# Attention keys and queries in two fp32r parts, four heads over the partitions, rows copied within SBUF

## The edit

Keys and queries become two fp32r parts (high, low) each. A head has 32 rows, 8 dimensions x 4 copies: high key with high query, high with low, low with high, and a fourth copy that carries bias and maxima. Four heads fill the 128 partitions, and a product reads 32 of them. The query is computed with tokens on the partitions and turned by TensorE; the keys' rows are copied from SBUF to SBUF and rounded to fp32r by GpSimd. The two own blocks of 128 tokens are put in reverse order, and the first slab's own keys are held twice, so the own-block scores go in pieces of 128 queries. Score units are one head by two key blocks, where they were two heads by one.

```diff
-SPLIT = ((0, 0), (1, 0), (2, 0), (0, 1), (1, 1), (0, 2))
-ROW_MAX = 96
-ROWS = ROW_MAX + 3
+COPIES = 4
+STAGED = 2
+FIXED = COPIES - 1
+KEYS = T + OWN
+AGAIN = SLAB
+PAIR = 2
-SLOTS = 4
+SLOTS = 3
 # SyncE
-                for k in range(3):
-                    store_part(("k0", "q"), k, scratch_kq, parts_kq)
-                for run in range(len(RUNS)):
-                    load_k(0, run, scratch_kq[:, :, 0:SLAB])
-                    load_q(len(RUNS) - 1 - run, scratch_kq[:, :, SLAB:])
...
-                for k in range(3):
-                    store_part(("k1",), k, scratch_k1, parts["k1"])
-                for run in range(len(RUNS)):
-                    load_k(1, run, scratch_k1)
+                def load_rows(s, g, copy, part, to, start, size):
+                    rows = raw_rows[copy::COPIES, g % STAGED, to:to + size]
+                    source = k_parts[part][g * JW:(g + 1) * JW, start:start + size]
+                    sp.dma_start(rows, source).then_inc(rows_s[s][g], 16)
+                def load_group(s, g):
+                    if g >= STAGED:
+                        sp.wait_ge(rows_done_s[s], g - STAGED + 1)
+                    for copy in range(FIXED):
+                        part = 0 if copy < 2 else 1
+                        sp.wait_ge((k_high_s, k_low_s)[part], s + 1)
+                        load_rows(s, g, copy, part, 0 if s == 0 else AGAIN + OWN, 0, SLAB)
+                        if s == 0:
+                            load_rows(s, g, copy, part, AGAIN, 0, OWN)
+                for g in range(NG):
+                    load_group(0, g)
+                for g in range(NG):
+                    load_group(1, g)
+                    if g < DECAYS:
+                        sp.wait_ge(tile_free_s, (g + 1) * SLABS_TILES)
+                        load_decay(g + DECAYS)
 # GpSimd
+                def split_query():
+                    q = q_all.rearrange("p (t c) -> p t c", c=COPIES)
...
+                    pool.tensor_copy(q[:, :, 0:3:2].bitcast(F32R),
+                                     q_full.unsqueeze(2).to_broadcast([P, OWN, 2])).then_inc(q_high_s, 1)
+                    pool.wait_ge(q_high_s, 1)
+                    pool.tensor_tensor(q[:, :, 1], q_full, q[:, :, 0], ALU.subtract).then_inc(q_low_s, 1)
+                def round_rows(s, g):
+                    cols = slice(0, SLAB + OWN) if s == 0 else slice(SLAB + OWN, KEYS)
...
+                    pool.wait_ge(rows_s[s][g], 16 * FIXED * (2 if s == 0 else 1))
+                    pool.tensor_copy(k_rows[:, g, cols], raw_rows[:, g % STAGED, cols]).then_inc(rows_done_s[s], 1)
-                def split_maxima(hh):
+                def split_maxima(G):
...
+                    pool.tensor_copy(high.bitcast(F32R), tops).then_inc(top_link_s, 1)
+                    pool.wait_ge(top_link_s, G + 1)
+                    pool.tensor_tensor(low, tops, high, ALU.subtract).then_inc(top_parts_s, 1)
...
+                    if n == 15:
+                        split_query()
...
+                round_rows(0, 0)
+                round_rows(0, 1)
                 inverse_deviation(norm2[1])
                 minus_mean(1)
...
+                round_rows(0, 2)
                 split_maxima(0)
-                split_maxima(1)
                 for G in range(LAST):
                     p, g = divmod(G, NG)
-                    if G + 1 < LAST:
-                        split_maxima(2 * G + 2)
                     if p == 0:
                         own_tile(g, 0)
+                        own_tile(g, 1)
                     if G == 0:
...
+                        round_rows(0, 3)
+                    elif G < NG:
+                        round_rows(1, G - 1)
+                    elif G == NG:
+                        round_rows(1, NG - 1)
                     if G + 1 < LAST:
-                        split_maxima(2 * G + 3)
+                        split_maxima(G + 1)
 # ScalarE
-                def maxima(hh):
-
-                    h = hh % (2 * NG) * 2
-                    act.wait_ge(top_turned_s, hh + 1)
-                    act.activation(q_rows[ROW_MAX:ROWS, q_cols(h, 0, 2 * OWN)], mx_ps[ROW_MAX:ROWS, 0:2 * OWN],
-                                   ACT.Copy).then_inc(top_rows_s, 1)
+                def keys_high(s):
+                    act.wait_ge(k_ps_s, s + 1)
+                    if s > 0:
+                        for g in range(NG):
+                            act.wait_ge(rows_s[0][g], 16 * FIXED * 2)
+                    act.activation(k_parts[0].bitcast(F32R), aux_ps, ACT.Identity, bias=b_k).then_inc(k_high_s, 1)
+                def maxima(G):
+
+                    act.wait_ge(top_turned_s, G + 1)
+                    act.activation(q_less_top[G % 2], mx_ps, ACT.Copy).then_inc(top_rows_s, 1)
...
                 normalise(1)
+                turned(norm2[1])
                 maxima(0)
-                turned(norm2[1])
-                exp(0)
+                keys_high(1)
 # TensorE
                 def tile(b):
...
-                    pe.matmul(tile_ps[b % 2], q_rows[0:ROW_MAX, q_cols(h, i * P, P)],
-                              k_rows[0:ROW_MAX, k_cols(h, p * SLAB, SLAB)], start=True, stop=True).then_inc(tile_s, 1)
+                    at = key_column(1, 0, i) if p == 1 else OWN if i == 0 else 0
+                    pe.matmul(tile_ps[b % 2], q_plain[rows_of_head(j), g, i * P:(i + 1) * P],
+                              k_rows[rows_of_head(j), g, at:at + SLAB], start=True, stop=True).then_inc(tile_s, 1)
                 def scores(u):
...
-                    for j in range(2):
-                        h = g * GH + 2 * pair + j
-                        ins = pe.matmul(score_ps[u % 2][:, j * OWN:(j + 1) * OWN],
-                                        k_rows[0:ROWS, k_cols(h, p * SLAB + s * P, P)],
-                                        q_rows[0:ROWS, q_cols(h, 0, OWN)], start=True, stop=True)
+                    for k in range(PAIR):
+                        s = PAIR * pair + k
+                        to = score_ps[u % 2][:, k * OWN:(k + 1) * OWN]
+                        if p == 0 and s < NI:
+                            for i in range(NI):
+                                at = key_column(p, s, i)
+                                ins = pe.matmul(to[:, i * P:(i + 1) * P], k_rows[rows, g, at:at + P],
+                                                q_less_top[G % 2][rows, i * P:(i + 1) * P], start=True, stop=True)
+                        else:
+                            at = key_column(p, s, 0)
+                            ins = pe.matmul(to, k_rows[rows, g, at:at + P], q_less_top[G % 2][rows], start=True, stop=True)
...
+                def turn_query(n):
...
+                        for half in range(2):
+                            for k in range(2 * NI):
+                                g, i = 2 * half + k // NI, k % NI
+                                ins = pe.transpose(gate_ps[half][:, k * P:(k + 1) * P], q_blocks[:, i, g], ident)
+                            ins.then_inc(q_turned_s, 1)
 # ahead of the loop
-                tile(6)
-                turn_maxima(0)
                 pe.wait_ge(v_done_s, 1)
                 turn(norm2[1])
+                tile(6)
                 tile(7)
-                scores(0)
+                keep_clock(acc_ps[1], 1)
+                pe.wait_ge(xt_s, norm2[1].nth + 1)
+                keys(1)
+                tile(8)
+                turn_maxima(0)
+                tile(9)
...
-                        if k == (4 if G == 0 else 3) and G + 1 < LAST:
-                            turn_maxima(2 * G + 2)
+                        if k == 6 and G + 1 < LAST:
+                            turn_maxima(G + 1)
...
-                        if k == 7 and G + 1 < LAST:
-                            turn_maxima(2 * G + 3)
```

More of the change, by code:

```diff
@@ L63, in slopes, with two_parts @@
     return np.array([start * start ** i for i in range(H)], np.float32)
[L66 to L73, removed]
+def two_parts(a):
+    a = np.asarray(a, np.float64)
+    m, e = np.frexp(a)
+    high = np.ldexp(np.round(m * 4096) / 4096, e)
+    return [high.astype(np.float32), (a - high).astype(np.float32)]
 def order_of(core):
@@ L79, in order_of, with key_columns, key_column @@
     own = np.arange(r * OWN, (r + 1) * OWN)
-    return np.concatenate([own, np.setdiff1d(np.arange(T), own)])
+    return np.concatenate([own.reshape(NI, P)[::-1].reshape(-1), np.setdiff1d(np.arange(T), own)])
+def key_columns(core):
+    pos = order_of(core)
+    at = np.concatenate([pos[:SLAB], pos[:OWN], pos[SLAB:]])
+    block = np.full(KEYS, NI - 1)
+    block[AGAIN:AGAIN + OWN] = 0
+    return at, block
+def key_column(p, s, i):
+    if p == 1:
+        return AGAIN + OWN + s * P
+    return (AGAIN if s < NI and i == 0 else 0) + s * P
 def positions(core):
-    bf = mybir.dt.np(BF16)
     sl = slopes().astype(np.float64)
     pos = order_of(core)
[L89 to L104, removed]
+    first = pos[:OWN].min()
+    at, block = key_columns(core)
+    mine = pos[block * P] // P
```

(156 more changed lines are left out.)

151 lines of the change are left out of this document (43 added, 108 removed).

## What the kernel has to compute

```python
x = x + 0.5 * ffn(layernorm(x))        # 16 experts, top 2, and a shared one; ffn adds its own input
# attention: 16 heads of 8 dimensions
q, k, v = split(layernorm(x) @ W_qkv + b_qkv)
bias = slopes[:, None, None] * minimum(idx[None, :] - idx[:, None], 0)
scores = einsum('bhtd,bhsd->bhts', q, k) / sqrt(8) + bias
y = einsum('bhts,bhsd->bhtd', softmax(scores), v)
x = x + y @ W_proj + b_proj
x = x + 0.5 * ffn(layernorm(x))
```

## The kernel as it stood

| | |
|---|---|
| measured, median of 3 | 188.92 us |
| the profiled execution's own time | 190.17 us |
| its span on the slowest core (core 7) | 188.4 us |
| spans of the 8 cores | 182.7 to 188.4 us |
| busy: TensorE, VectorE, ScalarE, GpSimd | 147.0, 109.0, 96.1, 78.5 us |
| TensorE busy in 76 to 90 us, granted clock | 3.58 of 14 us, 0.51 |
| TensorE busy in 110 to 130 us, granted clock | 12.41 of 20 us, 0.74 |
| TensorE busy in 130 to 146 us, granted clock | 15.24 of 16 us, 1.00 |

### Profiler output for the unedited kernel

The page is one execution under the profiler, slowest core; times in us unless marked ns, Lnnn a source line. Parts: engine busy times, 40 slices in busy tenths (PEclk is TensorE's granted clock), DMA queues, the critical chain, the costliest instruction groups (busy, mean ns, idle before and its releaser), DMA issues.

```text
span 188.4 us, 2833 instructions; the slowest of 8 cores (182.7 to 188.4 us)
## 1 busy us (share of the span) xinstructions
PE 147.0 (78%) x930; PEld 91.2 (48%) x930; DVE 109.0 (58%) x295; ACT 96.1 (51%) x187; POOL 78.5 (42%) x151
## 2 busy tenths in 40 slices
PE   1769989899999980006899990399899998889992
PEld 1649856667766650002453440144444543458781
DVE  6383838975594753004887871138887860235871
ACT  3036246337455842100378782058788899723560
POOL 8376668299395313000348546003631330020470
PEclk9965589999999997555999999559999999999999
DMA  4871122981000222320013122000000000000000
GB/s 117 238 280 75 76 78 80 222 144 74 19 0 3 84 65 75 85 62 4 2 56 112 44 71 62 20 3 0 0 5 0 0 5 0 0 3 0 0 0 28
DMA packets 8756, 10.33 MB, mean 55 GB/s; under 512 B 548, under 2 KB 7140, under 8 KB 8564
## 3 DMA queue, kind: packets, MB, share of 16 engines
q1 hardware_dynamic: 8743, 10.17, 18.9%
HBM read 9.05 MB, written 1.11 MB: 54 GB/s over the span
## 4 chain that ended last, share of the span: by engine, by line
PE 57%; DMA 13%; issue 12%; DVE 7%; ACT 4%; SPq 3%; POOL 2%; POOLq 0%; DVEq 0%; ACTq 0%
PE psum L1056 17%; PE psum L1112 7%; PE psum L1253 7%; DMA k_rows<-k_parts_dram 7%; PE psum L1231 6%; PE psum L1204 5%; DMA x<-in_x_dram 3%; PE psum L1096 3%; DMA k_parts_dram<-parts_k 2%; SPq L427 2%; PE psum L1131 2%; ACT probs L692 2%; PE psum L1216 2%; PE psum L1031 2%; DVE x_n L805 1%
## 5 line engine op out<-in xcount | busy, mean ns | idle before, releaser
L1204 PE MATMUL psum<-k_rows,q_rows 96*128 96x512 bf16 x64 | 26.0, 414 | 24.6 <-issue 15.6
L692 ACT ACTIVATE probs<-psum 128x512 f32<-128x512 f32 x64 | 35.9, 595 | 8.6 <-PE psum L1231 7.5
L400 POOL TENSOR_TENSOR hidden_low<-hidden,hidden_high 128x512 fp32r<-128x512 f32 (+3 forms) x25 | 28.3, 1135 | 22.7 <-ACT hidden_high L653 22.5
L916 DVE CUSTOM_DVE_ANT_0 silu<-psum,decay 128x512 f32<-128x512 f32 x32 | 21.0, 689 | 19.6 <-PE psum L1204 19.5
L909 DVE TENSOR_REDUCE top<-psum 128x1 f32<-128x512 f32 x32 | 21.3, 687 | 15.1 <-PE psum L1204 14.9
L1231 PE MATMUL psum<-q_rows,k_rows 99*128 99x256 bf16 x128 | 24.8, 283 | 1.5 <-ACT probs L692 1.3
L507 POOL CAST top_parts<-top 128x4 bf16<-128x4 f32 x16 | 3.1, 192 | 45.1 <-DVE top L924 24.1
L653 ACT ACTIVATE hidden_high<-hidden 128x512 fp32r<-128x512 f32 (+3 forms) x27 | 15.0, 558 | 13.0 <-DVE hidden L864 13.0
L1056 PE MATMUL psum<-xT_high,w_gate_up_high 128*128 128x512 f32 (+1 forms) x51 | 21.0, 412 | 0.5 <-DVE gated L847 0.5
L1204 PEld LDWEIGHTS psum<-k_rows,q_rows 96*128 96x128 bf16 x64 | 6.4, 102 | 30.8 <-issue 16.0
L1253 PE MATMUL psum<-probs,v 128*32 128x256 f32 x256 | 21.1, 406 | 0.0
(11 more groups left out here) (130 smaller groups left out, 251.1 us busy)
## 6 DMA issues: line engine op xcount, KB each, us to landing
k_rows<-in_k_rows_dram SPq DMA_DIRECT2D x1, 1632.0 KB
decay_exp<-in_decay_exp_dram SPq DMA_DIRECT2D x1, 1024.0 KB, 39.4
decay<-in_decay_dram SPq DMA_DIRECT2D x4, 256.0 KB, 10.4
probs<-in_gate_up_dram SPq DMA_DIRECT2D x1, 640.0 KB, 8.6
kq_parts_dram<-parts_kq SPq DMA_DIRECT2D x3, 192.0 KB, 1.9
x<-in_x_dram SPq DMA_DIRECT2D x2, 256.0 KB, 4.7
probs<-in_down_dram SPq DMA_DIRECT2D x1, 512.0 KB, 7.6
probs<-in_gate_up_dram SPq DMA_DIRECT2D x1, 448.0 KB, 7.4
```

The costliest lines, as they stand in the source:

```text
L400: eng.tensor_tensor(hid_parts[1][n % RING][rows, 0:F.width], hid[n % HID][rows, 0:F.width], hid_parts[0][n % RING][rows, 0:F.width].bitcas ...
L692: act.activation(probs[:, w % SLOTS, pair * 2:pair * 2 + 2], score_ps[u % 2].rearrange("p (j t) -> p j t", j=2), ACT.Exp).then_inc(exp_s, 1)
L916: dve.tensor_tensor_reduce(junk[:, b % 2], tile_ps[b % 2], table, 1.0, -3.0e38, ALU.add, ALU.max, top[:, b:b + 1]).then_inc(tile_free_s, 1)
L1204: pe.matmul(tile_ps[b % 2], q_rows[0:ROW_MAX, q_cols(h, i * P, P)], k_rows[0:ROW_MAX, k_cols(h, p * SLAB, SLAB)], start=True, stop=True).t ...
```

## Measured

The kernel now needs 5.0% more time.

The kernel after takes 199.0 us (median of 4 runs, 196.85 to 199.46) beside 189.25 us for the kernel before on the same chip: a ratio of 1.050, 95% interval 1.040 to 1.059. It is slower, where faster was forecast.

The account below looks back on a forecast made before the run. TensorE was taken to bound the kernel as a whole, with transfers holding it up where the change acts. 188.9 - 22 (stops, 13 and 9) + 4 (GpSimd) = 171 us, range 163 to 179.

Parts of the forecast that it names:

- The step that failed: Loop between the stops: paced almost evenly, per eight tiles VectorE 8 x 0.686 us, ScalarE 8 x 0.595 plus 2 x 0.590 us.
- The first stop: TensorE's 15.63 us standstill before the first score tile, while keys and queries travel through DRAM; 13 us taken as won.
- The second stop: Wait for the second slab's rows, 7.6 us for TensorE and 9.6 us for VectorE; 9 us taken as won.
- GpSimd's late split of the maxima: First slab: own-block products and a rounding delay GpSimd's split by perhaps 1 us in each of four groups, 4 us lost.
- The way to end slower that was named: Own-block 128-column fp32r products cost like plain fp32, GpSimd's queue holds first-slab groups: 26 us back, about 193 us; slower 0.03.

## Looking back

### Why the prediction was wrong

The forecast was 171 us from 189, and the kernel took 199.0. The main cause: the score products now read 32 of TensorE's 128 rows, and with them TensorE's granted clock falls to 0.50 (1.2 GHz) at about 75 us and stays there to about 172 us, so that TensorE, full at this clock, sets the pace of the attention. What made it fall is not shown (a gap of 1.2 us stands just ahead on every core); that it does not come back is. With the same products read over all 128 rows (zeros in the added rows, three of four heads left out) the clock fell for some microseconds on seven of eight cores too, but came back; it was 1.00 in 90 to 160 us and the time 175.04 us: 24.0 us less than the kernel after, 7.2% under the kernel before. From the other side, the kernel before with its bf16 products cut from 96 and 99 rows to 32 was at 0.50 in 130 to 146 us instead of 1.00 and took 226.0 us.

- **The step that failed** was that VectorE and ScalarE go on pacing the loop between the stops. The sum held no term for TensorE's clock; it took for granted that products of the same columns cost the same whatever their rows. In its place the runs showed TensorE full at half clock: a second-slab group took 9.9 us (splits of the maxima at 136.8, 146.7 and 156.6 us), where VectorE's eight tiles need 5.5 us. Within the attention, the page before had shown the clock low only around the two stops, where TensorE stood idle, which hid that it can stay low at full occupancy. And the step was weak without the clock: before, such a group already took 7.1 us (splits at 135.9 and 150.1 us, two groups apart), with TensorE the busiest engine (15.24 of 16 us, beside 12.96 us of VectorE and 13.06 us of ScalarE):

```profile
130.00:146.00 16.00, 15.24 (x146) 7.42 (x146) 12.96 (x24) 13.06 (x27) 6.16 (x21) 1.00 0.01 2
```

- **What the 24.0 us are made of.** Not all is the clock. Changes of the array between 32-row products and others cost 0.13 us of the kernel's time each at full clock (64 of them added 8.4 us above a control with the same small products over 128 rows) and about 0.29 us of TensorE's time at half clock. The run over all 128 rows with 64 such changes put back, four a group more than the kernel after has, still had a clock of 1.00 in the loop and took 186.3 us. So, if a change costs the same in both kernels, at least 12.7 us (199.0 - 186.3) come from the half clock, which makes each change dearer too, and at most 11.3 us would remain of the changes at full clock. The finer division stays open. The Trainium skill, page "TensorEngine Tiling (Array Packing)", Key Properties, says that changing the tiling mode drains the engine; the traces agree that a change costs time, with the 0.29 and 0.13 us above; they do not show a drain as such.
- **The first stop, 13 us, was right.** VectorE's first tile started at 87.0 us before and at 73.6 us after on the slowest cores, and at 84.8 and 70.7 us in the median of the eight.
- **The second stop, 9 us, was right as a mechanism.** No wait of TensorE for the second slab's rows is left; the copied rows cost one wait of 2.4 us on GpSimd, for the first slab's.
- **GpSimd's late split of the maxima, 4 us, was too small**, as the run over all 128 rows shows, where the clock is out of the way from 90 us on. In its chain of waits GpSimd stands between two groups, for each group of the first slab:

```profile
97.64 2.53 POOL probs L520 x2
100.17 0.55 POOL k_rows L499
100.73 0.15 POOL q_all L511
100.94 0.21 POOL q_all L513
101.16 5.72 issue
```

  Own blocks, rounding and split (the rounding 0.6 to 0.8 us, where 1.2 us was estimated) are 3.4 us in a row, behind the exponentials and ahead of the next group's scores. A first-slab group takes 9.9 us there (splits at 79.8 and 119.4 us, four groups apart), where it took 6.7 us before and a second-slab group takes 7.2 us. The net gain of that run up to its last value product is 14.3 us (163.5 us before, 149.2 us there); of the 13.1 us of the first stop there and the 9.6 us that VectorE stood in the second, some 8.4 us were given back, twice what was put down. That this is GpSimd's order is read from the chain and not tested by a run of its own; the microseconds at half clock ahead of 90 us are in it too. With the clock held the forecast would have been near: 175 for 171 us.
- **The way to end slower that was named**, own-block scores in pieces of 128 columns and GpSimd's queue, was not the main one that happened. It was put at 26 us, of which 16 us were GpSimd's (4 us in each of four groups). Over all 128 rows at full clock a unit of four such pieces took 0.16 us longer than one of two full pieces (0.56 to 0.66 us beside 0.40 to 0.50 us of modelled span), 2.6 us over 16 units and not the other 10 us. GpSimd's half came nearer: a first-slab group took 3.2 us more than before.
- **Two rivals that fell** as causes of the half clock. The fp32r type: it ran at clock 1.00 over 128 rows. The changes of the array's shape alone: they ran at clock 1.00 too. But giving full rows to the score units only, with the tiles left at 32 rows, left the clock at 0.50 (with zeros in the added rows, so the zeros are not what brings it back) and took 232.5 us, as the array then changed shape between nearly all products. And at 64 rows, with as many changes as in the kernel after and zeros in the added rows, some cores came back to full clock early in the loop and others late, so that the time swung between 198.9 and 211.7 us over the runs. How many rows, in what part of the work, keep the clock is not settled by these runs.

### What to carry to other kernels

When a change packs small products onto fewer rows of TensorE, price the loop at half clock as well as at full, and look whether TensorE then becomes the bound: here a group of eight tiles took a full TensorE 9.9 us at half clock, where VectorE needs 5.5 us. Removing 23 us of stops won only 14.3 us even at full clock, with the rows read in full, since the next chain (exponentials, GpSimd, split, next group) was close behind; work in an in-order queue ahead of a short but urgent operation has to be priced as a chain, not by the engine's idle time. Read the granted clock ahead of the busy shares: 90% busy at 0.50 is not a better used engine.

### What the runs showed of the hardware that was not expected

The clock stayed at half while TensorE was full: with score products of 32 rows it was 0.50 on all eight cores from 130 to 160 us, where TensorE was busy 30.00 of 30 us. On one core it fell about 2 us after a gap of 1.19 us, with TensorE busy 1.00 of each microsecond from 72 to 76 us and granted clocks of 1.00, 1.00, 0.60 and 0.50. Full-row clock-keeping products of 512 columns between the tiles did not prevent it.

Products of different heads, on different rows of the array, run side by side. In the timeline of TensorE after the change a score product (L1236) and a tile (L1202) of another head start together:

```profile
133.25 0.58 PE L1236 MATMUL psum<-q_less_top,k_rows 32*128 32x256 f32 x1
133.26 0.79 PE L1202 MATMUL psum<-k_rows,q_plain 32*128 32x512 f32 x1
133.26 0.57 PE L1236 MATMUL psum<-q_less_top,k_rows 32*128 32x256 f32 x1
133.27 0.79 PE L1202 MATMUL psum<-k_rows,q_plain 32*128 32x512 f32 x1
133.63 0.42 PE L1236 MATMUL psum<-q_less_top,k_rows 32*128 32x256 f32 x2
133.99 1.08 PE L1256 MATMUL psum<-probs,v 128*32 128x256 f32 x8
```

Four score products and two tiles, 2048 columns, start here within the 0.74 us before the next value products (133.99 us); one after the other at 1.2 GHz they would take 1.71 us (an estimate). The Trainium skill, page "TensorE: Matmul & The Clock Gate", Part 3, recommends exactly this for small products. The trace agrees that they overlap; what the overlap won was less than the half clock and the switches took.
